# A transformer prologue: half-swapped projections by TensorE, bias and turning fused on VectorE, key loads on a second queue

**Trace summary.** One profiled execution on the slowest core, in us unless ns is written; L12 is line 12 of the kernel. 1 busy time (PEld: TensorE's weight loads), 2 busy tenths in 40 slices (PEclk: granted clock), 3 DMA queues, 4 the chain that ended last, 5 costly groups with the idle time before them and its releaser, 6 DMA issues.

```text
span 644.3 us, 14204 instructions
## 1 busy us (share of the span) xinstructions
PE 561.3 (87%) x5124; PEld 238.2 (37%) x5186; DVE 486.5 (76%) x1652; ACT 399.0 (62%) x913; POOL 247.2 (38%) x424
## 2 busy tenths in 40 slices
PE   4105799999999999999899999999799999999975
PEld 2101333343434344443334344443334354334334
DVE  4775888888888877878788886878688877888113
ACT  2110177667676768668576767677466766776851
POOL 6253675131313145675303244784304142213123
PEclk9656889999999999999999999999899999999995
DMA  7432223001010101120320201221220201200001
GB/s 194 118 105 84 51 67 97 23 28 33 18 45 4 49 2 35 49 84 26 100 70 8 75 2 40 70 83 52 76 64 13 73 5 47 62 3 2 3 1 33
DMA packets 18421, 32.16 MB, mean 50 GB/s; under 512 B 2320, under 2 KB 13232, under 8 KB 16624
## 3 DMA queue, kind: packets, MB, share of 16 engines
q1 hardware_dynamic: 17568, 30.42, 16.2%
q10 hardware_dynamic: 784, 0.84, 0.6%
HBM read 19.32 MB, written 7.34 MB: 41 GB/s over the span
## 4 chain that ended last, share of the span: by engine, by line
PE 69%; ACT 10%; DVE 8%; DMA 6%; issue 3%; SPq 2%; POOL 1%; another core or an unknown queue 0%; ACTq 0%; DVEq 0%; POOLq 0%
PE bank L929 23%; PE bank L976 18%; PE bank L984 16%; ACT probs L646 6%; PE bank L856 4%; PE bank L907 2%; PE bank L850 2%; DVE masked L826 2%; PE bank L892 2%; DMA rot<-rot 2%; DMA scratch_q<-qk_parts 2%; DVE top_lo L831 1%; DMA qg<-top_partsT 1%; ACT xn L573 1%; ACT ctxT L616 1%
## 5 line engine op out<-in xcount | busy, mean ns | idle before, releaser
L646 ACT ACTIVATE probs<-bank 128x512 f32<-128x512 f32 (+3 forms) x768 | 337.7, 491 | 159.0 <-PE bank L976 125.3
L984 PE MATMUL bank<-kg,qg 125*128 125x512 bf16 (+3 forms) x768 | 245.9, 333 | 54.9 <-DMA kg<-scratch_k 36.8
L826 DVE CUSTOM_DVE_ANT_0 masked<-bank,causal 128x256 bf16<-128x256 f32 (+3 forms) x512 | 228.2, 485 | 75.6 <-PE bank L984 73.7
L976 PE MATMUL bank<-qg,kg 128*128 128x512 bf16 (+3 forms) x706 | 220.4, 329 | 4.1 <-ACT probs L646 2.8
L929 PE MATMUL bank<-probs,vg 128*32 128x256 f32 (+3 forms) x3072 | 204.3, 338 | 3.4 <-ACT ctxT L616 1.1
L831 DVE TENSOR_REDUCE top_lo<-bank 128x1 f32<-128x512 f32 x256 | 163.5, 683 | 28.8 <-PE bank L984 28.5
L539 POOL TENSOR_SCALAR_AFFINE_SELECT probs<-probs 128x512 f32<-128x512 f32 x128 | 81.4, 636 | 269.9 <-ACT probs L646 269.9
L976 PEld LDWEIGHTS bank<-qg,kg 128*128 128x128 bf16 x768 | 72.1, 97 | 147.6 <-ACT probs L646 106.2
L929 PEld LDWEIGHTS bank<-probs,vg 128*32 128x32 f32 x3072 | 60.6, 108 | 125.1 <-issue 94.9
L984 PEld LDWEIGHTS bank<-kg,qg 125*128 125x128 bf16 x768 | 75.8, 99 | 83.7 <-issue 42.3
L826 DVE DVE_READ_ACCUMULATOR2_ANT top<- 128x1 f32 x512 | 41.7, 81 | 0.0
(11 more groups left out here) (65 smaller groups left out, 365.2 us busy)
## 6 DMA issues: line engine op xcount, KB each, us to landing
qg<-scratch_q SPq DMA_DIRECT2D x48, 192.0 KB
kg<-scratch_k SPq DMA_DIRECT2D x24, 192.0 KB
rot<-rot SPq DMA_DIRECT2D x32, 128.0 KB, 2.4
scratch_k<-qk_parts SPq DMA_DIRECT2D x8, 384.0 KB, 2.6
scratch_q<-qk_parts SPq DMA_DIRECT2D x8, 384.0 KB, 2.9
turn<-in_tables SPq DMA_DIRECT2D x4, 512.0 KB
qg<-top_partsT SPq DMA_DIRECT2D x128, 3.0 KB
kg<-scratch_k SPq DMA_DIRECT2D x24, 48.0 KB
```

The costliest lines, as they stand in the source:

```text
L646: nc.scalar.activation(probs[u % P_RING][:, j, 0:width(t)], bank[score_bank(e)[0]][:, 0:width(t)], ACT.Exp, scale=SCALE).then_inc(exp_done, 1)
L826: nc.vector.tensor_tensor_reduce(masked[:, m % M_RING, 0:w], bank[MAX_BANK + m % M_RING][:, 0:w], causal[:, CHUNK - w:CHUNK], 1.0, LOWEST, ...
L976: nc.tensor.matmul(bank[sbank][:, 0:w], kg[k][:, jk, P * kt:P * (kt + 1)], qg[k][:, j, q0:q0 + w], start=True, stop=True).then_inc(scores, 1)
L984: nc.tensor.matmul(bank[MAX_BANK + m % M_RING][:, 0:mw], qg[k1][0:MAX_ROW, j, P * T:P * (T + 1)], kg[k1][0:MAX_ROW, jk, key:key + mw], sta ...
```

**Starting point.**

| | before |
|---|---|
| time, median of 3 runs | 646.14 us (645.56 to 647.4) |
| time of the profiled execution | 646.08 us |
| its span on the chip | 644.3 us |
| PE busy | 561.3 us (87%) |
| DVE busy | 486.5 us (76%) |
| ACT busy | 399.0 us (62%) |
| POOL busy | 247.2 us (38%) |
| mean traffic of the DMA engines | 50 GB/s |

**Reference program.**

```python
q = (x @ Wq + bq); k = (x @ Wk + bk); v = (x @ Wv + bv)
# per head; x1 = even columns, x2 = odd columns; cos, sin by position and pair
layer 0: concatenate([x1 * cos - x2 * sin, x1 * sin - x2 * cos])
layer 1: stack([x1 * cos - x2 * sin, x1 * sin + x2 * cos])
scores = einsum('bhqd,bhkd->bhqk', q, k) / sqrt(8)
attn = softmax(where(causal, scores, -inf))
out = einsum('bhqk,bhkd->bhqd', attn, v) @ Wo + bo
x = x + out
x = x + (ln(x) @ int4(kernel) + bias + (ln(x) @ a) @ b)
```

**Change tried.** For the two chunks of the prologue (layer 0, batch 0), five things change.

- The weights get two more blocks of 128 columns, `q_swapped` and `k_swapped`, the columns of `Wq` and `Wk` with their halves exchanged, and the bias columns get the same. TensorE computes the exchanged copy by a projection of its own into another bank; the eight transfers `rot<-rot` of the prologue are gone. Chunks prepared in the loop keep theirs.
- ScalarE's bias additions and VectorE's table products become one VectorE instruction that reads the bank: (bank + bias) * table. The whole prologue then has two of them and a sum for each of four tensors.
- All eight subtractions of the splits run on VectorE; five or so ran on GpSimd. The rounding stays on ScalarE.
- The tables come from HBM written out for all 128 partitions (1 MB a layer, one transfer) instead of 8 rows repeated 16 times; that of layer 1 is loaded after the loads of groups 0 and 1.
- The `kg` loads of groups 0 and 1 are issued by ScalarE, the `qg` loads by SyncE. Fills of `qg` and `kg`, the statistics and the normalisation of chunks 2 and 3 are put at other places.

```diff
@@ SyncE
                 if i == 1:
-                    for a in range(2):
-                        sp.dma_start(turn[:, 0, a, :], tables[0, a].unsqueeze(1).to_broadcast([HEAD, HEADS, SEQ])) \
-                            .then_inc(turn_in[0], 16)
-            for a in range(2):
-                sp.dma_start(turn[:, 1, a, :], tables[1, a].unsqueeze(1).to_broadcast([HEAD, HEADS, SEQ])) \
-                    .then_inc(turn_in[1], 16)
+                    sp.dma_start(turn[:, 0, :, :], tables[0]).then_inc(turn_in[0], 16)
...
             for i in range(PER_BATCH):
                 for s in (1, 0):
-                    swap(0, i, s)
-            for i in range(PER_BATCH):
-                for s in (1, 0):
                     spill(0, i, s)
-            load(0)
-            load(1)
+            for G in range(2):
+                load(G, ("q",))
+            sp.dma_start(turn[:, 1, :, :], tables[1]).then_inc(turn_in[1], 16)
@@ GpSimd
-            for i in range(PER_BATCH):
-                for rest_of in (rest_of_part0, rest_of_part1):
-                    for s in ((1, 0) if i == 0 else (1,)):
-                        rest_of(pool, nc.gpsimd, 0, i, s)
-            pool.wait_ge(part2[1], PER_BATCH)
             fill_k(2)
@@ ScalarE
-            act.wait_ge(small_in, 32)
-            for i in range(PER_BATCH):
-                for s in (1, 0):
-                    add_qk_bias(0, i, s, HEAD_BANK[QK[s]][i])
-            for i in range(PER_BATCH):
-                for s in (1, 0):
-                    round_part0(0, i, s)
-                for s in (1, 0):
-                    round_part1(0, i, s)
+            first, second = ((0, 0, 1), (0, 0, 0)), ((0, 1, 1), (0, 1, 0))
+            for chunk in first:
+                round_part0(*chunk)
+            round_part1(*first[0])
+            round_part0(*second[0])
+            round_part1(*first[1])
+            round_part0(*second[1])
+            for chunk in second:
+                round_part1(*chunk)
+            for G in range(2):
+                load_rows(act, G, "k")
@@ VectorE
+            def turn_products(i, s):
+                h, ts = half_of_rot(0, i), slice(CHUNK * i, CHUNK * (i + 1))
+                dve.wait_ge(proj[s], i + 1)
+                nc.vector.scalar_tensor_tensor(rot[:, h, s, 0, :], bank[HEAD_BANK[QK[s]][i]][:, :], cols_sb[:, 0, s:s + 1],
+                                               turn[:, 0, 0, ts], ALU.add, ALU.mult).then_inc(turned[s], 1)
+                dve.wait_ge(proj_swapped[s], i + 1)
+                nc.vector.scalar_tensor_tensor(rot[:, h, s, 1, :], bank[HEAD_BANK[QK[s] + "_swapped"][i]][:, :],
+                                               cols_sb[:, 0, 2 + s:3 + s], turn[:, 0, 1, ts], ALU.add, ALU.mult) \
+                    .then_inc(turned[s], 1)
+                sum_of_turn(dve, nc.vector, 0, i, s)
...
             for i in range(PER_BATCH):
                 normalise(0, i)
+            dve.wait_ge(small_in, 32)
+            dve.wait_ge(turn_in[0], 16)
+            turn_products(0, 1)
+            turn_products(0, 0)
+            rest_of_part0(dve, nc.vector, 0, 0, 1)
+            turn_products(1, 1)
+            rest_of_part1(dve, nc.vector, 0, 0, 1)
+            rest_of_part0(dve, nc.vector, 0, 0, 0)
+            turn_products(1, 0)
+            rest_of_part1(dve, nc.vector, 0, 0, 0)
+            rest_of_part0(dve, nc.vector, 0, 1, 1)
+            rest_of_part0(dve, nc.vector, 0, 1, 0)
+            rest_of_part1(dve, nc.vector, 0, 1, 1)
+            rest_of_part1(dve, nc.vector, 0, 1, 0)
             for i in range(PER_BATCH, CHUNKS):
                 dve.wait_ge(x_in[i], 16)
                 stats(0, i)
-            fill_q(1)
-            fill_q(2)
-            for i in range(PER_BATCH):
-                for s in (1, 0):
-                    times_table(dve, nc.vector, 0, i, s)
-                    sum_of_turn(dve, nc.vector, 0, i, s)
-            rest_of_part0(dve, nc.vector, 0, 1, 0)
-            normalise(0, 2)
-            rest_of_part1(dve, nc.vector, 0, 1, 0)
-            normalise(0, 3)
@@ TensorE
-            for kinds in (("ln_T",), ("k", "q"), ("v",)):
-                for i in range(PER_BATCH):
-                    for kind in kinds:
-                        left[kind] = use(kind, 0, i, HEAD_BANK[kind][i])
+            for i in range(PER_BATCH):
+                use("ln_T", 0, i, HEAD_BANK["ln_T"][i])
+            for i in range(PER_BATCH):
+                for kind in ("k", "k_swapped", "q", "q_swapped"):
+                    use(kind, 0, i, HEAD_BANK[kind][i])
+            for i in range(PER_BATCH):
+                pe.wait_ge(turned[1], 2 * i + 1)
+                use("v", 0, i, HEAD_BANK["v"][i])
```

More of the change, by code:

```diff
@@ L132 @@
     _at, _d = 0, {}
-    for _name, _n in (("q", DIM), ("k", DIM), ("v", VF[_l]), ("o", DIM)):
+    for _name, _n in (("q", DIM), ("k", DIM), ("v", VF[_l]), ("o", DIM)) + ((("q_swapped", DIM), ("k_swapped", DIM))
+                                                                             if _l == 0 else ()):
         _d[_name] = (_at, _n)
@@ L156, in hybrid @@
         weights = [sb(f"weights{l}", [P, W_AT[l][1]]) for l in range(LAYERS)]
-        cols_sb = sb("cols_sb", [P, LAYERS, 2])
+        cols_sb = sb("cols_sb", [P, LAYERS, 4])
         rows_sb = sb("rows_sb", [P, ROW_N])
@@ L196, in hybrid @@
         assert S_RING == 2 and J % S_RING == 0
-        HEAD_BANK = {"q": (0, 1), "k": (2, 3), "v": (4, 5), "ln_T": (6, 7)}
+        HEAD_BANK = {"q": (0, 1), "k": (2, 3), "q_swapped": (4, 5), "k_swapped": (6, 7), "v": (2, 3), "ln_T": (6, 7)}
         scratch = [[nc.dram_tensor(f"scratch_{'qk'[s]}{l}", (BATCH, PARTS, HEAD, HEADS, SEQ), BF16, kind="Internal").ap()
@@ L226, in hybrid @@
         proj, biased, turned, rot_done = sems("proj"), sems("biased"), sems("turned"), sems("rot_done")
+        proj_swapped = sems("proj_swapped")
         swapped = [[sem(f"swapped_{name}{h}") for h in range(2)] for name in QK]
@@ L283, in part, with by_dma @@
             return qk_parts[:, half_of_rot(l, i), s, a, :]
+        def by_dma(l, i):
+            return prepared(l, i) - PER_BATCH
         def times_table(eng, ns, l, i, s):
             h, ts = half_of_rot(l, i), slice(CHUNK * (i % PER_BATCH), CHUNK * (i % PER_BATCH + 1))
-            eng.wait_ge(turn_in[l], 32)
-            eng.wait_ge(swapped[s][h], 32 * ((prepared(l, i) + 1) // 2))
+            eng.wait_ge(turn_in[l], 16)
+            eng.wait_ge(swapped[s][h], 32 * ((by_dma(l, i) + 1) // 2))
             for a in range(2):
@@ L306, in rest_of_part1, with load_rows @@
             ns.tensor_tensor(part(s, 2, l, i), rot[:, h, s, 1, :], part(s, 1, l, i), ALU.subtract).then_inc(part2[s], 1)
+        def load_rows(queue, G, rows):
+            l, b, g, n, k = group(G)
+            queue.wait_ge(spilled, 16 * 2 * (CHUNKS * l + PER_BATCH * (b + 1)))
+            if G >= BUFS:
+                queue.wait_ge(scores, PER * (G - BUFS + 1))
+            elif rows == "q":
+                queue.wait_ge(q_filled, k + 1)
+            else:
+                queue.wait_ge(k_filled, k + 1)
+            heads = slice(J * g, J * (g + 1))
+            nj = 1 if l == 0 else J
+            for r in range(PARTS):
+                at = r * HEAD * PARTS
+                if rows == "q":
+                    queue.dma_start(qg[k][at:at + HEAD * PARTS, :, :].rearrange("p h n -> p (h n)"),
+                                    scratch[l][0][b, :, :, heads, :].rearrange("a d h n -> d a (h n)")) \
+                        .then_inc(group_in[k], 16)
+                else:
+                    of = scratch[l][1][b, r, :, J * g:J * g + nj, :].rearrange("d h n -> d (h n)")
+                    queue.dma_start(kg[k][at:at + HEAD * PARTS, 0:nj, :].rearrange("p h n -> p (h n)"),
+                                    of.unsqueeze(1).to_broadcast([HEAD, PARTS, nj * SEQ])).then_inc(group_in[k], 16)
         block = ctx.enter_context(nc.Block())
@@ L333, in swap @@
             def swap(l, i, s):
-                sp.wait_ge(biased[s], prepared(l, i))
+                sp.wait_ge(biased[s], by_dma(l, i))
                 h = half_of_rot(l, i)
@@ L338, in swap, with load @@
                     sp.dma_start(rot[to:to + P // 2, h, s, 1, :], rot[of:of + P // 2, h, s, 0, :]).then_inc(swapped[s][h], 16)
[L340 to L363, removed]
+            def load(G, parts_of=("q", "k")):
+                for rows in parts_of:
+                    load_rows(sp, G, rows)
             def send_max_rows(G, c):
@@ L419, in _ @@
             fill_k(0)
+            fill_k(1)
             def inv_std(site, i):
@@ L461, in _ @@
             pool.wait_ge(v_zeros, BUFS)
-            fill_k(1)
+            pool.wait_ge(part2[0], PER_BATCH)
             for i in range(PER_BATCH, CHUNKS):
                 inv_std(0, i)
-            for i in range(PER_BATCH):
-                for rest_of in (rest_of_part0, rest_of_part1):
-                    for s in ((1, 0) if i == 0 else (1,)):
```

(41 more changed lines are left out.)

**Forecast.** The prediction took the serial stretch ahead of the loop as the bound: 14.5 us saved up to the last spill and 1.0 us in the loads sum to 15.5 us, giving 630.6 us, range 627.3 to 634.0 us.

**Outcome.** Faster: a run takes 2.7% less time than it did.

The changed kernel takes 629.5 us (median of 4 runs, 627.73 to 631.73) against 646.77 us (median of 4, 645.56 to 648.09): a ratio of 0.9734, 95% interval 0.9697 to 0.9772, or 17.3 us less by the medians.

What follows compares the result with a forecast made beforehand.

Steps and rivals of the forecast that it cites:

- Its frame: Serial stretch before the loop, TensorE idle 36.79 us; what the first loop matmul gains should reach the end nearly whole.
- the 11.63 us: Prologue, before the change: the exchange of halves alone was said to lie on the chain for 11.63 us, up to 26.0.
- The sum: Whole prologue: 14.5 us up to the last spill plus 1.0 us in the loads, 15.5 us saved; first loop matmul near 39.5.
- The start of turning: Prologue: VectorE starts once projections and layer-0 table are there, estimated at 14.5 us; chunk 2 had landed by 16.57.
- the extra projections: Prologue, TensorE: claimed off the path, running while the table is still arriving; no separate size given.
- VectorE's work: Start of turning to last spill: 20 instructions at 0.69 us, 13.8 us, plus 0.7 us of waits; spill near 29 us.
- The way from the last spill to the loop: End of the prologue: spill unchanged at 2.55 us, loads 1.0 us sooner, first loop matmul near 39.5 us.
- The spill: Last spill of the prologue: claimed to keep its 2.55 us.
- the loads: Group 0, last key load: two queues issue it 1 to 2 us sooner, but bytes collide more; 1.0 us counted.
- The way to the other side: Loop: late chunks 2, 3 and the 1 MB table delay exchanges, group 4 waits for keys; about 648 us; slower: chance 0.02.

**Why the prediction was right.**

The forecast was 630.6 us (627.3 to 634.0) from 646.14; measured were 629.5 us. Its frame held: the prologue is a serial stretch, and what the first matmul of the loop gains reaches the end. It came at 39.52 us instead of 55.04, where 39.5 had been forecast, and the rest of the span kept its length (589.26 and 588.48 us). That the two lengths agree to 0.8 us is in part luck, for over the traces of the eight kernels that were run the same part takes 586.1 to 594.5 us. The 15.5 us are made up of 12.3 us up to the start of turning, 3.7 us from there to the last spill, and a loss of 0.5 us from the last spill to the loop.

**The main cause of the gain** is the earlier start of the turning, 13.67 us instead of 26.00. Its largest part, 7.3 of 12.3 us, is not the exchange of halves by TensorE but the form of the table transfers. In the kernel before with nothing changed but that both tables came written out for 128 partitions, not as 8 rows repeated 16 times by the transfer, turning started at 18.69 us, the loop at 47.51 instead of 55.04, and the time was 637.14 us against 646.39: about half of the gain. With repeated tables the chunks 2 and 3 of the input and the exchange behind them were late, and VectorE does the statistics of these chunks ahead of the turning. The exchange took 11.63 us on the chain of waits there and 2.33 to 2.37 us in the three kernels that exchange by transfers with written-out tables. The Trainium skill (DMA: Bandwidth & Descriptors, "Why a DMA increments its semaphore by 16 and not by 1") says that a transfer runs on the largest number of engines up to 16 that divides the slowest dimension of both its sides. By that rule a source of 8 x 16 x 1024 runs on 8 engines and a tile of 128 partitions on 16, and the trace agrees: a DMA share of 0.52 and 196 GB/s while the repeated tables moved, 0.89 and 369 GB/s with the written-out ones.

**The exchange by projection** is worth less than the 11.63 us suggest that the exchange transfer takes in the kernel before. With the exchange put back to transfers in the changed kernel, and the bias to ScalarE, turning started at 17.40 us and the loop at 42.23, 3.7 and 2.7 us later than with the projection; the time was 633.66 us. The prediction took the 11.63 us as what the exchange cost. The sum was not hurt by it, since it went by the landing of the table and of chunk 2 and not by that length, but an engineer who had dropped the exchange and kept the table's form would have been misled. The remaining 1.3 us of the earlier start (18.69 to 17.40) come with the fills of `qg` moved off the way: with only the tables written out, the exchange had landed at 16.83 us and VectorE was filling until 18.65. This is read from the chain of waits and was not tried by itself.

**The start of turning** was put at 14.5 us because the table had to be ahead of chunk 2, seen at 16.57 us. The table landed at about 10.1 us in its new form. VectorE waited for the projection instead, and began at 13.67: 0.8 us sooner than forecast, from another limit than the one that set the number. For the same reason the extra projections did not run while the table was arriving, as forecast: all projections began after it had landed, and the wait for the first swapped one cost VectorE another 0.39 us.

**VectorE's work** was mis-sized only a little: forecast were twenty instructions at 0.69 us and 0.7 us of waits, 14.5 us, and 13.78 us were measured. In the kernel before, the same stretch took 17.50 us, and its trace shows two things that made it longer. The first is that VectorE ran beside GpSimd:

```profile
26.00 1.29 DVE L291 TENSOR_TENSOR rot<-rot,turn 128x512 f32<-128x512 f32 x2 [2.06 <-DMA rot<-rot]
27.32 0.69 DVE L296 TENSOR_TENSOR rot<-rot 128x512 f32<-128x512 f32 x1
...
32.95 3.16 POOL L306 TENSOR_TENSOR qk_parts<-rot,qk_parts 128x512 bf16<-128x512 f32 x2
33.46 3.19 DVE L291 TENSOR_TENSOR rot<-rot,turn 128x512 f32<-128x512 f32 x2
...
36.69 1.52 DVE L296 TENSOR_TENSOR rot<-rot 128x512 f32<-128x512 f32 x1
```

Two table products took 3.19 us there instead of 1.29, and three of the four sums 1.52 us instead of 0.69, together 4.4 us more. The second stands in the chain of waits, ahead of the last spill:

```profile
38.90 0.69 DVE rot L301
39.59 0.72 DVE xn L674
40.31 0.30 issue
40.62 2.25 DVE xn L674 x3
42.87 0.61 DVE qk_parts L306
```

VectorE normalised chunk 2, which nobody was waiting for, between the last two subtractions: 3.3 us on the chain (39.59 to 42.87), of which some 2.5 come after the end of the rounding that the last subtraction needs. The change puts this behind the splits. Moving the subtractions from GpSimd to VectorE was not needed for either: with six of the eight back on GpSimd, the products still fused and the normalisation still put after the splits, the stretch took 13.31 us and the kernel 629.38 us. Of the 4.2 us between 17.50 and 13.31, 2.4 lie in the turning of the four tensors (12.2 us before, 9.85 there) and 1.8 behind it. With the products unfused and all subtractions on VectorE the stretch took 12.82 us. In neither run was the stretch longer than the 13.78 us of the change. The two causes are read from the traces; neither the fusing nor the place of the normalisation was tried by itself.

**The way from the last spill to the loop is the step that failed.** The spill was to keep its 2.55 us, and with a second queue issuing, the loads were to end 1.0 us sooner. The way grew instead, from 11.54 to 12.07 us. The growth is the spill, which took 3.10 us. The last two spills now leave 0.61 us apart and no longer 2.86; in all five kernels where they leave 0.5 to 0.6 us apart the last one takes 3.10 to 3.15 us, in the three where they leave 2.9 us apart 2.54 to 2.55. The loads gained nothing: the last key load of group 0 was issued 2.26 us after the last spill had landed instead of 3.60, and then took 6.58 us instead of 5.26, so it landed 8.84 us after that spill, against 8.86 before. Issuing was not the limit. The layer-1 table behind the loads was not to blame, since with it moved away the last key load took 6.71 us. The Trainium skill (the same page, "Issuing engines are not separate DMA queues") says that transfers of all issuers end up on the same 16 engines and that a second issuer saves only issuing time; the trace agrees, with 1.3 us saved in issuing and 1.3 us more in the transfer. That the loads of groups 0 and 1 now share the engines sooner is the likely cause, but the key loads on one queue again were not tried. One lead was left: these loads too have 8 rows as their outermost dimension, like the repeated tables, and in the kernel before, with nothing but them in flight, the DMA share (the last figure but one) stays near one half:

```profile
51.00:53.00 2.00, 0.00 (x0) 0.00 (x0) 0.00 (x0) 0.00 (x0) 0.00 (x0) 0.50 0.49 112
53.00:55.00 2.00, 0.00 (x0) 0.00 (x0) 0.00 (x0) 0.00 (x0) 0.00 (x0) 0.50 0.51 154
```

Loads laid out otherwise were not tried.

The sum still came out, 15.5 us forecast and 15.52 measured, because errors cancelled, which is luck: 1.6 us more were saved up to the last spill (27.45 us where 29 had been forecast), 0.8 of them at the start of turning and 0.7 in VectorE's work, and 1.5 us less behind it.

The way to the other side, that chunks 2 and 3 prepared late would make the loop wait, did not come about: the part of the span from the first loop matmul on took 588.48 us, against 589.26.

**What to carry to other kernels.**

A long transfer on the chain of waits is first to be compared with the same transfer elsewhere in the trace: 11.63 us for what takes 2.4 us is a wait behind something, and the thing ahead of it is worth looking at before the transfer itself is designed away. A table that the transfer repeats over the partitions and that stands at the start of the queue is worth trying written out in HBM: here this one edit gave 9.2 of 17.3 us and needed no change to any engine's work. A second queue is worth having when issuing is the limit; here the last key load was issued 1.3 us sooner after the spill and landed no sooner.

**What the runs showed of the hardware.**

- A load that repeats 8 rows over 128 partitions held the DMA engines to a share of 0.52 and 196 GB/s, and what was queued behind it waited: 256 KB of `x`, issued at 3.3 us, landed after 13.2 us in the kernel before and after 15.33 us with the other table moved away. Written out, the tables went at 369 GB/s, and the same chunk of `x`, issued at 2.4 us, had landed by 11.81.
- VectorE and GpSimd slow each other by operand place. A VectorE sum of two SBUF operands took 0.69 us alone and 1.08 to 1.52 us beside GpSimd, and two products of SBUF operands took 3.19 us instead of 1.29; a product with one operand in PSUM took 0.73 to 0.75 us either way. The Trainium skill (GPSIMD Engine Reference, "Specifications") names contention for VectorE instructions with two SBUF inputs, and these numbers agree.
- Runs of one kernel spread by more than some of the prologue parts under study (the four of the change by 4.0 us), and the granted TensorE clock differs between traces that have the same loop. With the exchange by transfers and the late table, the profiled execution had a span of 636.7 us, of which 594.5 lay behind the first loop matmul, and from 69 to 84 us the clock was granted at 0.68; with the early table the span was 631.4 us, 588.2 of it behind that matmul, and the clock in that window 1.00:

```profile
69.00:84.00 15.00, 14.71 (x65) 5.73 (x63) 11.23 (x38) 9.96 (x19) 14.29 (x17) 0.68 0.16 46
```

```profile
69.00:84.00 15.00, 13.85 (x92) 4.79 (x92) 12.56 (x33) 11.58 (x22) 12.81 (x15) 1.00 0.24 72
```

TensorE was busy for nearly the whole window in both, but got 65 matmuls done in one and 92 in the other. In the first, TensorE was busy for 0.32 us from 63 to 66 us, and the clock, at 1.00 from 51 to 63 us, was granted at 0.50 from 66 to 78 us, which is the lower of its two levels (1.2 and 2.4 GHz). In the second it was busy for 1.57 us from 63 to 66 us and the clock stayed at 1.00, the upper level. So the medians tell parts of a few microseconds apart poorly, and the moment of the first loop matmul, taken from the trace, is the better measure of the prologue. Why TensorE had less to do at that point in one of the two is not settled.
